# End block of the relation stage without GpSimd, with biases added in the projection stage, joins ahead, and small unused products between TensorE's parts

### Which function is being tuned?

```python
def _L1_gnn_ref(node_features, edge_index, edge_relations, ...):   # node_features = layernorm(x)
    enh = node_features + 0.1 * query_emb[None, :]
    Q, K, V = enh @ Wq + bq, enh @ Wk + bk, enh @ Wv + bv           # 4 heads of 64
    ...
    w = ex / denom[dst]
    agg = segment_sum(w[:, :, None] * V[src], dst)
    msgs = where(deg[:, None, None] > 0, agg, V)
    out = msgs.reshape(N, H * D) @ Wo + bo
    x = out + node_features
    return (x - mean(x)) / sqrt(var(x) + 1e-05) * gamma + beta

x = x + _L1_gnn_ref(_layernorm(x), ...)
# the router of the last part, on layernorm(x)
w = softmax(feat @ Wr + br)
```

### Which lines change?

In the projection stage VectorE adds bo to the normed rows and beta to x, group by group, after TensorE has turned the rows; the store of the normed rows waits for that. In the end block GpSimd has no work: VectorE divides, and multiplies by gamma. The bias products of one row are gone (the router's bias is added by VectorE at the end). Three groups are joined ahead, with four buffers for the loaded values in place of two. The statistics are split from the inversion of the root (know), so that VectorE does other work between. TensorE runs 12 or 20 products of 128x128 bf16 by itself into a PSUM bank that nobody reads (stay_awake), after each turn, projection and score.

```diff
             for dst, source in table_loads[1:]:
                 sp.dma_start(dst, source).then_inc(tables_loaded, 16)
             for i, (t0, n) in enumerate(groups):
-                sp.wait_ge(ready, t0 + n)
+                sp.wait_ge(biased, i + 1)
                 sp.dma_start(normed_d[:, t0:t0 + n, :], normed[:, t0:t0 + n, :]).then_inc(kept, 16)
                 sp.wait_ge(taken, 2 * (t0 + n))
                 sp.dma_start(table.rearrange("(t p) n -> p t n", p=P)[:, t0:t0 + n, :],
...
+            def bias_rows(i):
+                t0, n = groups[i]
+                v.wait_ge(turned, (i + 1) * KD)
+                nc.vector.tensor_tensor(normed[:, t0:t0 + n, :], normed[:, t0:t0 + n, :],
+                                        rows2[:, 0, :].unsqueeze(1).broadcast_to([P, n, D]), ALU.add).then_inc(biased, 1)
+                nc.vector.tensor_tensor(x[:, t0:t0 + n, :], x[:, t0:t0 + n, :],
+                                        rows2[:, 1, :].unsqueeze(1).broadcast_to([P, n, D]), ALU.add).then_inc(shifted, 1)
...
+                bias_rows(i)
                 take(i)
...
-    RM, RN = 2, 4
-    wo, gamma, beta = sb("wo", [P, KD, D]), sb("gamma", [P, D]), sb("beta", [P, D])
-    wr, flat = sb("wr", [P, KD, E]), sb("flat", [1, D + E])
+    RM, RN, AHEAD = 4, 4, 3
+    wo, gamma = sb("wo", [P, KD, D]), sb("gamma", [P, D])
+    wr, br = sb("wr", [P, KD, E]), sb("br", [P, E])
...
             each = -(-len(weight_loads) // (G - RM))
             for i in range(RM, G):
                 fetch_msgs(i)
-                if i + 1 >= RN and i + 1 < G:
-                    fetch_final(i + 1)
...
-                var, mean = moments[:, side, ts, 1], moments[:, side, ts, 0]
-                step.link(nc.vector.tensor_scalar(var, var, LN_EPS, None, ALU.add))
-                inverse(var, rstd[:, side, ts], asked[side], rooted[side], i + 1)
-                nc.vector.scalar_tensor_tensor(offset[:, side, ts], mean, -1.0, rstd[:, side, ts], ALU.mult,
-                                               ALU.mult).then_inc(known[side], 1)
+                step.link(nc.vector.tensor_scalar(moments[:, side, ts, 1], moments[:, side, ts, 1], LN_EPS, None, ALU.add))
+                v.sem_inc(asked[side], 1)
...
+            def know(i, side):
+                t0, n = groups[i]
+                ts = slice(t0, t0 + n)
+                v.wait_ge(rooted[side], i + 1)
+                invert(moments[:, side, ts, 1], rstd[:, side, ts])
+                nc.vector.scalar_tensor_tensor(offset[:, side, ts], moments[:, side, ts, 0], -1.0, rstd[:, side, ts],
+                                               ALU.mult, ALU.mult).then_inc(known[side], 1)
...
             def join(i):
                 t0, n = groups[i]
                 v.wait_ge(msgs_in[i % RM], 16 * (i // RM + 1))
+                part = sums[:, t0:t0 + n, 0:D].rearrange("p t (h c) -> p t h c", h=H)
+                nc.vector.tensor_tensor(part, part, recip[:, t0:t0 + n, :].unsqueeze(3).broadcast_to([P, n, H, C]),
+                                        ALU.mult).then_inc(divided, 1)
                 v.wait_ge(divided, i + 1)
                 for t in range(t0, t0 + n):
                     nc.vector.scalar_tensor_tensor(sums[:, t, 0:D], msgs[:, i % RM, t - t0, :], lone[:, t, :],
...
             def add_rows(i):
                 t0, n = groups[i]
+                v.wait_ge(scaled, t0 + n)
+                mine = final[:, i % RN, 0:n, :]
+                nc.vector.tensor_tensor(mine, mine, gamma[:, :].unsqueeze(1).broadcast_to([P, n, D]),
+                                        ALU.mult).then_inc(gained, 1)
                 v.wait_ge(gained, i + 1)
-                v.wait_ge(shifted, i + 1)
...
-            for i in range(G + 2):
-                if i < G:
-                    join(i)
-                if 0 <= i - 1 < G:
+            step.link(nc.vector.reciprocal(recip[:, :, :], recip[:, :, :]))
+            for i in range(AHEAD):
+                join(i)
+            v.wait_ge(weights_in, 16 * len(small_loads))
+            for i in range(1, G + 2):
+                if i - 1 < G:
                     take(i - 1)
                 if 0 <= i - 2:
                     add_rows(i - 2)
+                if i - 1 + AHEAD < G:
+                    join(i - 1 + AHEAD)
+                if i - 1 < G:
+                    know(i - 1, 0)
+                if 0 <= i - 2:
+                    know(i - 2, 1)
...
+            step.link(nc.vector.tensor_tensor(gate[:, :, :], psG[:, :, :], br[:, :].unsqueeze(1).broadcast_to([P, NT, E]),
+                                              ALU.add))
...
-
-        @block.gpsimd
-        def _(pool):
-            def divide(i):
-                t0, n = groups[i]
-                part = sums[:, t0:t0 + n, 0:D].rearrange("p t (h c) -> p t h c", h=H)
-                nc.gpsimd.tensor_tensor(part, part, recip[:, t0:t0 + n, :].unsqueeze(3).broadcast_to([P, n, H, C]),
-                                        ALU.mult).then_inc(divided, 1)
-
-            def shift(i):
-                t0, n = groups[i]
-                nc.gpsimd.tensor_tensor(xs[:, t0:t0 + n, :], xs[:, t0:t0 + n, :],
-                                        beta[:, :].unsqueeze(1).broadcast_to([P, n, D]), ALU.add).then_inc(shifted, 1)
-
-            def gain(i):
-                t0, n = groups[i]
-                pool.wait_ge(scaled, t0 + n)
-                mine = final[:, i % RN, 0:n, :]
-                nc.gpsimd.tensor_tensor(mine, mine, gamma[:, :].unsqueeze(1).broadcast_to([P, n, D]),
-                                        ALU.mult).then_inc(gained, 1)
-
-            pool.wait_ge(shares, 1)
-            divide(0)
-            divide(1)
-            pool.wait_ge(weights_in, 16 * len(small_loads))
-            shift(0)
-            for i in range(G):
-                if i + 2 < G:
-                    divide(i + 2)
-                gain(i)
-                if i + 1 < G:
...
                     out = projected_rows[:, j, :]
-                    nc.tensor.matmul(out, c.ones[0:1, :], flat[:, 0:D], start=True, stop=False)
                     for k in range(KD):
                         last = nc.tensor.matmul(out, mT[:, i % 2, k, j * P:(j + 1) * P], wo[:, k, :],
-                                                start=False, stop=(k == KD - 1))
+                                                start=(k == 0), stop=(k == KD - 1))
                     if j % 2 or j == n - 1:
                         last.then_inc(projected, 1)
 
                 t0, n = groups[i]
                 pe.wait_ge(copied_last, (i + 1) * KD)
                 for t in range(t0, t0 + n):
-                    nc.tensor.matmul(psG[:, t, :], c.ones[0:1, :], flat[:, D:D + E], start=True, stop=False)
                     for k in range(KD):
                         last = nc.tensor.matmul(psG[:, t, :], xT[:, k, t * P:(t + 1) * P], wr[:, k, :],
-                                                start=False, stop=(k == KD - 1))
+                                                start=(k == 0), stop=(k == KD - 1))
                 if i == G - 1:
                     last.then_inc(gated, 1)
+
+            def stay_awake(count):
+                for _ in range(count):
+                    nc.tensor.matmul(psF[:, 0:P], c.identb[:, :], c.identb[:, :], start=True, stop=True)
 
             for i in range(G + 2):
                 if i < G:
                     turn(i)
+                    stay_awake(12)
                     if i == 0:
                         pe.wait_ge(weights_in, 16 * len(small_loads))
                     project(i)
+                    stay_awake(20)
                 if i >= 2:
                     turn_last(i - 2)
+                    stay_awake(12)
                     score(i - 2)
+                    stay_awake(20)
 
         @block.scalar
         def _(act):
...
                 nc.scalar.activation(rstd[:, side, t0:t0 + n], moments[:, side, t0:t0 + n, 1],
                                      ACT.Sqrt).then_inc(rooted[side], 1)
-                act.wait_ge(known[side], i + 1)
 
             def normalize(i):
                 t0, n = groups[i]
-                root(0, i)
+                act.wait_ge(known[0], i + 1)
                 for t in range(t0, t0 + n):
                     mine = final[:, i % RN, t - t0, :]
                     nc.scalar.activation(mine, mine, ACT.Identity, bias=offset[:, 0, t:t + 1],
...
-                root(1, i)
+                act.wait_ge(known[1], i + 1)
                 wait_after(act, turned_last, KD * (i - 1))
                 for t in range(t0, t0 + n):
...
-            for i in range(G + 2):
+            copy(0)
+            for i in range(1, G + 2):
                 if i < G:
                     copy(i)
-                if 0 <= i - 1 < G:
+                if i - 1 < G:
+                    root(0, i - 1)
+                if i >= 2:
+                    root(1, i - 2)
+                if i - 1 < G:
                     normalize(i - 1)
```

(80 more changed lines are left out.)

### What does the profiler show before the change?

How to read it: one execution, slowest core, us unless ns; L and a number is a source line. 1 busy time by engine, 2 the same in 40 slices (tenths; PEclk the granted TensorE clock), 3 DMA queues, 4 the chain that set the end, 5 groups by cost and what they waited for, 6 DMA issues and landing times. The chain is left out here.

```text
span 3742.2 us, 49356 instructions
## 1 busy us (share of the span) xinstructions
PE 2582.6 (69%) x11125; PEld 1631.0 (44%) x11126; DVE 2239.4 (60%) x6196; ACT 1264.2 (34%) x3246; POOL 1838.2 (49%) x1927
## 2 busy tenths in 40 slices
PE   0455665533665551699975878888738878899998
PEld 0333443322433330466653533333326645556556
DVE  5467777757775647344436567878778865233333
ACT  0233444213554551355541210000039933322333
POOL 1277777337777753477710167777627842000000
PEclk9777778766887876899987965555569975899999
DMA  2655565314445541422231279999927752000000
GB/s 79 132 150 156 156 155 157 64 47 130 134 127 122 134 101 37 87 33 34 57 36 45 84 272 354 350 357 354 315 76 224 225 149 71 1 1 0 0 0 34
DMA packets 376909, 471.39 MB, mean 126 GB/s; under 512 B 98995, under 2 KB 315210, under 8 KB 376610
## 3 DMA queue, kind: packets, MB, share of 16 engines
q0 software_dynamic: 82944, 223.79, 22.7%
q1 hardware_dynamic: 267356, 221.99, 19.8%
q10 hardware_dynamic: 26438, 23.66, 2.1%
HBM read 373.49 MB, written 95.79 MB: 125 GB/s over the span
## 5 line engine op out<-in xcount | busy, mean ns | idle before, releaser
L2514 POOL DMA_INDIRECT c_a_rows<-table,g_src_col x832 | 809.0, 972 | 353.0 <-issue 234.6
L2641 PE MATMUL c_a_psA<-c_a_rows,c_a_onehot 128*128 128x273 f32 (+1 forms) x1664 | 525.4, 453 | 97.3 <-ACT c_a_rows L2573 71.8
L1099 POOL DMA_INDIRECT r_a_rows<-table,r_a_slot x416 | 394.0, 947 | 128.2 <-issue 102.4
L2403 DVE TENSOR_TENSOR c_agg<-c_agg,c_a_psA 128x273 f32 (+1 forms) x832 | 355.2, 427 | 119.0 <-PE c_a_psA L2641 84.4
L2641 PEld LDWEIGHTS c_a_psA<-c_a_rows,c_a_onehot 128*128 128x128 f32 x1664 | 324.0, 215 | 221.5 <-ACT c_a_rows L2573 121.5
L1129 PE MATMUL r_a_psE<-r_query_parts,r_a_onehotT 128*128 x1248 | 341.9, 412 | 100.9 <-DVE r_store L1064 89.4
L2563 ACT ACTIVATE c_a_onehot<-iota,g_lane_col 128x128 f32<-128x128 f32 x832 | 265.7, 390 | 306.4 <-PE c_a_psA L2641 281.2
L2514 POOL DMA_INDIRECT t_a_rows<-table,g_src_col x288 | 272.3, 946 | 143.3 <-issue 84.4
L3568 DVE SCALAR_TENSOR_TENSOR xs<-l_e_psY,l_gate,xs 128x256 f32 (+1 forms) x200 | 83.5, 478 | 345.4 <-PE l_e_psY L3508 345.1
L3529 ACT ACTIVATE l_e_hidden<-l_e_psH,l_bias,l_scale 128x512 f32<-128x512 f32 (+1 forms) x224 | 162.7, 731 | 360.3 <-PE l_e_psH L3496 359.9
L1413 POOL TENSOR_TENSOR r_c_rows<-r_c_rows,r_store 128x256 f32<-128x256 f32 x312 | 201.3, 673 | 121.2 <-DMA r_c_rows<-spill 120.5
(11 more groups left out here) (605 smaller groups left out, 4747.5 us busy)
## 6 DMA issues: line engine op xcount, KB each, us to landing
spill<-r_a_rows SPq DMA_DIRECT2D x104, 512.0 KB
r_c_rows<-spill SPq DMA_DIRECT2D x104, 512.0 KB, 4.9
c_a_lanes<-g_lane_rows SPq DMA_DIRECT2D x104, 128.0 KB, 4.1
c_a_rows<-table,g_src_col POOLq DMA_INDIRECT x832
g_marks<-c_a_onehotT SPq DMA_DIRECT2D x104, 128.0 KB, 3.1
c_a_onehotT<-g_marks SPq DMA_DIRECT2D x104, 128.0 KB, 2.5
r_a_onehotT<-g_marks ACTq DMA_DIRECT2D x104, 128.0 KB
t_a_lanes<-g_lane_rows SPq DMA_DIRECT2D x72, 128.0 KB
```

Of the source, the lines that this page charges most:

```text
L1099: nc.gpsimd.indirect_dma_start(out=rows[:, b, k, :], out_offset=None, in_=table[:, :], in_offset=bass.IndirectOffsetOnAxis(ap=slot[:, b, k ...
L2403: nc.vector.tensor_tensor(place, place, psA[:, n % BANKS, 0:RW], ALU.add).then_inc(added, 1)
L2514: nc.gpsimd.indirect_dma_start(out=rows[:, q % RQ, k, 0:width + H], out_offset=None, in_=table[:, :], in_offset=bass.IndirectOffsetOnAxis( ...
L2641: nc.tensor.matmul(psA[:, n % BANKS, 0:RW], onehot[:, q % RING, k, :], rows[:, q % RQ, k, :], start=True, stop=True).then_inc(summed, 1)
```

### How long did it take before?

| what | value |
|---|---|
| time, median of 3 (lowest to highest) | 3740.65 us (3734.35 to 3748.9) |
| profiled execution: its time, its span | 3744.05 us, 3742.2 us |
| granted TensorE clock, mean of the span | 0.782 |
| busy share PE, DVE, ACT, POOL | 69%, 60%, 34%, 49% |
| projection stage | about 2098 to 2175 us of the span |
| end block | about 3036 to 3206 us of the span; the first expert product is at 3209.33 us |

### Faster or slower?

The edit saved 1.5% of the run time.

The kernel after takes 3687.26 us (median of 4, 3681.69 to 3690.35); the kernel before, beside it, 3742.69 us (3734.35 to 3748.9). The ratio is 0.9852, with a 95% interval from 0.9828 to 0.9875: faster by 55 us. The profiled execution took 3690.35 us, with a span of 3688.5 us.

A forecast was written before the change was run, and what follows sets the result against it. TensorE at half clock was taken to bound the end block, then VectorE at full clock. About 45 us gained there, 2 us charged to the projection stage and 2 us back from warm experts gave 3695 us, range 3672 to 3728.

The forecast's parts named there:

- At an unchanged clock nothing is gained: End block: at half clock, TensorE's 22.6 us per stretch, less 6.3 for one-row products, plus 7.7 for fillers, stays 24.0 us.
- The clock rises for most of the block: End block: full-array products replace one-row products and fill gaps, so TensorE's clock rises from 0.50 for most, not all.
- 15 to 16 us a group, VectorE 13 us busy: End block at full clock: VectorE sets the pace with about 13 us a group; with handoffs 15 to 16 instead of 24.
- TensorE's work at full clock: End block, per group: 4.2 us of projection, about 4 of transposes and scores, 3.9 of fillers: 12 us.
- 45 us for the block: End block: gain over four full stretches plus 15 us from the short first and last ones, about 45 us in all.
- GpSimd out: End block: VectorE takes two wide products from GpSimd, 1.23 us each, within its about 13 us a group.
- The projection stage: VectorE gets two additions of 1.2 us per group, mostly hidden in its 31.9 us wait for TensorE; 2 us charged.
- The warm start of the experts: Experts' stage after the end block: experts that start warm give 2 us back.
- The way to the other side: End block clock stays 0.50, fillers and missing biases cancel, projection stage loses 2 to 5 us: 3745 us; no change had 0.15.

### Why was the prediction right, and where its reasons were not?

The forecast was 3695 us, 3672 to 3728, faster with a chance of 0.83. The kernel went from 3742.7 to 3687.3 us, inside the range and 8 us below the forecast.

**The main cause.** In the end block (the stretch from its first VectorE operation to the first expert product, 173.3 us before and 114.5 us after) two limits lay one on the other, each of 20 us or more per group of four tiles. One was TensorE's work, busy for 22.6 of 24 us at half clock, about a third of it one-row bias products. The other was the old order's chain, in which VectorE, ScalarE and TensorE waited for one another in turn: VectorE stood still for 42.4 us of the block, waiting for square roots. The change lifted both. The removal of the one-row products and the new order together, without the fillers (small unused products that keep TensorE busy), gave 49.3 of the 55.4 us. The new order is three groups joined ahead in place of one, roots fetched later, and VectorE in GpSimd's place. It alone gave 14.5 us, since TensorE then stayed busy for 11.8 and 12.0 of 12 us at 0.50 in two stretches. The removal with fillers in the old order gave 13.3 us, since a loop of 20.4 us through all three engines remained. 14.5 + 13.3 is half of 55.4: neither is worth much until the other is done. With the new order in and no fillers, the removal of the one-row products brought 35 us more (14.5 to 49.3 us).

**"At an unchanged clock nothing is gained."** The step was: 22.6 us of TensorE's work, less 6.3 for the one-row products, plus 7.7 for the fillers, is 24.0 us again. It took TensorE's busy time for the only limit and the fillers for a given. With the fillers left out, the clock over the block was 0.65, not 0.84, and the block was 117.6 us long in place of 114.5, with TensorE busy for just 71.5 us of it. TensorE's work without the one-row products is short enough to need no high clock: in the middle of that block it was busy for 9.7 and 10.6 of 12 us at 0.72 and 0.69, which would be some 14 us at 0.50 (an estimate from these rows), against the 22.6 us of before. The state that the step speaks of, fillers at a clock of 0.50, was never run.

**"The clock rises for most of the block."** That came true: 1.00 in the middle groups and 0.84 over the block, from 0.51. But it was taken for the source of the whole gain. Of the rise from 0.51 to 0.84, the part from 0.65 up is the fillers', and that part is worth 5 us of time (3692.5 against 3687.3 us). The fillers alone, in the kernel before, raised the clock to 0.77 and changed nothing in the median (3742.1 us). Where TensorE was the only limit, with the new order in and the one-row products still there, the fillers were worth 12 us (a gain of 26.2 in place of 14.5 us).

**"15 to 16 us a group, VectorE 13 us busy."** Measured: 12.0 us a group, VectorE 9.5 to 10.6 us busy. The forecast of TensorE's work at full clock was good, 12 us against 11.2 us busy; but in the full groups it is this work, 4.2 us of fillers in it, that is the longest, and not VectorE's. The handoffs that the forecast added weren't there: with three joins ahead and the roots fetched later, VectorE had hardly a wait left (4.9 us for roots in the block). The forecast had 45 us for the block, though its own terms (8 to 9 us for each of four stretches, and 15 us for the ends) add up to 47 to 51 us; the block lost 58.8 us.

**What was luck.** The forecast never looked at the old order's chain. Had the change kept the old order, the same reasoning on clock and TensorE's work would have promised much the same 45 us; the kernel with just the one-row products moved and the fillers in gained 13.3 us (3728.5 us, with a clock of 0.73 over the block). The time came out because the change also removed that chain, for which the sum has no term.

**The new order.** The prediction mentioned it only as VectorE's added work. It carries much of the gain. With the one-row products gone and the fillers in, the new order is worth 41 us (3728.5 against 3687.3 us). Put back one at a time from the kernel after: one group joined ahead in place of three costs 26.5 us, as TensorE then waits six more times for a join (30.4 us in all); waiting for each root right behind its statistics costs 17.2 us, with 29.1 us of VectorE's waits in place of 4.9. These two are not to be added: both are waits in the same loop of the three engines.

**GpSimd out.** Its two products were counted as 2.5 us of extra work for VectorE per group, with nothing given back. By itself that exchange is worth nothing: with the division and the gamma product back on GpSimd the kernel took 3686.7 us. With the root waits back as well, it cost 13.5 us (3717.9 against 3704.4 us). Some 8.5 us of these are the small addition behind the statistics, in that kernel on the chain that sets the pace: twelve of them took 10.5 us in the block in place of 2.0.

**The projection stage**, with VectorE's two additions per group, was charged with 2 us; its stretch from the first normalizing to the last kv row grew by 0.4 us (74.6 to 75.0 us). VectorE waited less for TensorE ahead of the kv rows, 22.1 in place of 31.9 us. The term was right in kind and smaller in size.

**The warm start of the experts**, from TensorE's clock being up before they begin, was credited with 2 us; their stage went from 532.87 to 532.45 us, 0.4 us.

**The way to the other side** (clock at 0.50, 3745 us) had its condition wrong. The clock doesn't decide here: with both limits lifted and no fillers it was 0.65 and the kernel took 3692.5 us, with fillers alone it was 0.77 and the kernel took 3742.1 us.

On the clock, the Trainium skill, "TensorE: Matmul & The Clock Gate", section "What's actually happening", says that "the default state is throttled, and activity releases the throttle". With fillers between the parts the clock rose, from 0.65 to 0.84 and in the kernel before from 0.51 to 0.77, which agrees. In the kernel before TensorE was busy for 22.58 of 24 us at a granted clock of 0.50, which doesn't, if activity is read as the busy time of the profile; there the measurement decides.

**What stays open.** Why the fillers alone shortened the profiled block by 9.6 us and the median time not at all. What the moved biases bring alone, in the old order without fillers. What the four buffers for the loaded values, in place of two, bring: they stayed in every kernel with the new order. And why the kernel before holds 0.50 with TensorE 94% busy: the one-row products were there, but with fillers beside them the clock was 0.77. That the one-row products are what holds it down is not shown.

### What carries over to other kernels?

An engine that is 94% busy need not be the only limit: look for a second chain of nearly the same length before pricing what relieves it, since here two parts worth 13 us (with fillers) and 14.5 us apart gave 55 us together. Where engines hand a group round in a loop, give each one work of other groups between asking and using (joins ahead, a root fetched later). What fillers that raise TensorE's clock are worth depends on what else limits: 12 us here where TensorE's long work was the only limit, 5 us once that work was short, nothing while the chain of waits was still there. So measure the kernel without them before keeping them.

### What did the runs show of the hardware?

- A high busy share came with the low clock: 22.58 of 24 us at 0.50 in the kernel before. Without one-row products and without fillers TensorE was less busy (71.5 of 117.6 us) and the clock higher (0.65) than with one-row products and the same order (124.7 of 157.0 us, 0.57).
- Small operations on 128 x 4 elements take 0.17 us on VectorE and can take 1.5 to 1.8 us while GpSimd runs a wide one, and then end with it. In the kernel with fillers and moved biases in the old order, the product of two tensors that began at 3101.39 ended at 3103.14 us, GpSimd's at 3103.11 us. The Trainium skill, "SBUF — State Buffer", section "Who interferes with whom", has a VectorE instruction with two SBUF inputs contend with a GpSimd instruction that reads SBUF; the trace agrees. The same happened to a TENSOR_SCALAR with one tensor input: begun at 3099.30, it ended at 3100.84 us, beside a GpSimd product that ended at 3100.82 us. A RECIPROCAL of one tensor, begun at 3101.17 us inside GpSimd's next operation, took 0.18 us as ever.
- The start of the end block, which all these kernels reach by nearly the same instructions, lay between 3031.2 and 3044.2 us over eleven profiled executions. Single spans are not to be compared at 10 us.
